# One block of value matmuls for each key tile, instead of one for each query half

## What was changed

`values` no longer takes a half: it runs both halves, eight matmuls, in one go, and signals `s_pv` after them. It is called once for each tile, behind head `VALUES_AT = 1` of the following tile. The one wait for the evacuated `psO` stays ahead of the first block of a group's first tile. The last tile's two halves already followed each other.

```diff
+VALUES_AT = 1
...
-            def values(n, hg, t, h):
-
-                if h == 0:
-                    pe.wait_ge(s_exp, n * UNITS + G * (t + 1))
-                for g in range(G):
-                    last = mm(psO[32 * g:32 * g + 32, h * HALF:(h + 1) * HALF], V[:, hg, t, g, :],
-                              probs[:, (G * t + g) % 8, h * HALF:(h + 1) * HALF],
-                              start=(t == 0), stop=(t == T - 1), tile_position=(0, 32 * g))
-                if h == NH - 1:
-                    last.then_inc(s_pv, 1)
+            def values(n, hg, t):
+
+                pe.wait_ge(s_exp, n * UNITS + G * (t + 1))
+                for h in range(NH):
+                    for g in range(G):
+                        last = mm(psO[32 * g:32 * g + 32, h * HALF:(h + 1) * HALF], V[:, hg, t, g, :],
+                                  probs[:, (G * t + g) % 8, h * HALF:(h + 1) * HALF],
+                                  start=(t == 0), stop=(t == T - 1), tile_position=(0, 32 * g))
+                last.then_inc(s_pv, 1)
...
-                    if g % 2 == 1:
+                    if g == VALUES_AT:
                         if t == 0 and not first:
-                            values(n - 1, 1 - hg, T - 1, g // 2)
+                            values(n - 1, 1 - hg, T - 1)
                         elif t >= 1:
-                            if t == 1 and g == 1 and not first:
+                            if t == 1 and not first:
                                 pe.wait_ge(s_oev, n)
-                            values(n, hg, t - 1, g // 2)
+                            values(n, hg, t - 1)
                     beside(u, 2)
...
-            for h in range(NH):
-                values(N_GROUPS - 1, 1, T - 1, h)
+            values(N_GROUPS - 1, 1, T - 1)
```

## The program it belongs to

```python
dots = jnp.einsum('bhid,bhjd->bhij', q, k) * SCALE          # head size 64
attn = jax.nn.softmax(dots + conv[:, dist][None], axis=-1)  # bias by clipped distance
out = jnp.einsum('bhij,bhjd->bhid', attn, v)                # v has 16 columns for each head
x = x + _layernorm(out.transpose(0, 2, 1, 3).reshape(b, n, h * dv) @ W_out + b_out)
```

## The kernel as it stood

| what | before |
|---|---|
| median of 3 runs (lowest to highest) | 1077.19 us (1076.42 to 1080.09) |
| span of the profiled execution (its own time) | 1074.6 us (among the runs above the nearest is 1076.42) |
| TensorE busy | 901.3 us (84%) |
| VectorE busy | 729.9 us (68%) |
| ScalarE busy | 537.8 us (50%) |
| value matmuls (line 1132), 1024 records | 137.7 us busy, 11% of the chain that ended last |
| granted TensorE clock from 140 to 790 us | 0.98 to 1.00 of full speed |

### Its profile

One profiled execution on the slowest core, in us unless ns is written; L12 is line 12 of the kernel. 1 busy time (PEld: TensorE's weight loads), 2 busy tenths in 40 slices (PEclk: granted clock), 3 DMA queues, 4 the chain that ended last, 5 costly groups with the idle time before them and its releaser, 6 DMA issues.

```text
span 1074.6 us, 17688 instructions
## 1 busy us (share of the span) xinstructions
PE 901.3 (84%) x6329; PEld 431.3 (40%) x6329; DVE 729.9 (68%) x1679; ACT 537.8 (50%) x783; POOL 322.3 (30%) x308
## 2 busy tenths in 40 slices
PE   2117589899999989999988999999998868999784
PEld 1001233333334334334334433434454546775453
DVE  7319678768676867746867876685039747886886
ACT  2213264373474373364446348336664536877542
POOL 7013000010012036510232721203731373443663
PEclk9559799999999999999999999999999989999997
DMA  3594421020020003002001201000020013420611
GB/s 70 66 197 139 170 69 38 1 46 15 2 59 2 1 20 99 1 2 60 1 23 34 53 2 37 22 2 22 13 59 1 6 31 109 134 70 26 173 33 32
DMA packets 51458, 52.11 MB, mean 48 GB/s; under 512 B 7665, under 2 KB 38184, under 8 KB 51378
## 3 DMA queue, kind: packets, MB, share of 16 engines
q1 hardware_dynamic: 46002, 46.34, 17.2%
q0 software_dynamic: 5376, 4.70, 1.5%
HBM read 20.92 MB, written 18.11 MB: 36 GB/s over the span
## 4 chain that ended last, share of the span: by engine, by line
PE 56%; DVE 22%; DMA 7%; issue 6%; ACT 5%; POOL 3%; SPq 0%; DVEq 0%; another core or an unknown queue 0%; ACTq 0%; POOLq 0%
PE psO L1132 11%; PE psM L1083 10%; DVE mxh L1460 9%; PE psS L1156 8%; PE psS L1157 8%; DMA ext_dram<-ext 5%; DVE probs L1604 2%; ACT probs L851 2%; PE psO L1203 2%; DVE V L1613 2%; PE psO L1205 2%; PE psO L1204 2%; PE psS L1161 1%; PE psS L1203 1%; PE psS L1160 1%
## 5 line engine op out<-in xcount | busy, mean ns | idle before, releaser
L851 ACT ACTIVATE probs<-psS 128x1024 f32<-128x1024 f32 x256 | 261.0, 1024 | 265.4 <-PE psS L1161 205.7
L1460 DVE TENSOR_REDUCE mxh<-psM 128x1 f32<-128x512 f32 x480 | 313.8, 687 | 64.2 <-PE psM L1086 38.2
L1156 PE MATMUL psS<-Q,K 128*128 128x512 f16 x512 | 195.8, 382 | 5.3 <-ACT probs L851 2.3
L1083 PE MATMUL psM<-K,Q 128*128 128x512 f16 x480 | 181.5, 386 | 18.9 <-DVE mxh L1460 6.2
L1157 PE MATMUL psS<-Q,K 128*128 128x512 f16 x512 | 195.2, 381 | 0.0
L1132 PE MATMUL psO<-probs,V 128*32 128x512 f32 x1024 | 137.7, 611 | 0.1
L614 POOL TENSOR_TENSOR rstd<-vare,mhalf 128x8 f32<-128x8 f32 (+1 forms) x24 | 34.8, 1451 | 324.0 <-DVE vare L1341 307.2
L1083 PEld LDWEIGHTS psM<-K,Q 128*128 128x128 f16 x480 | 46.0, 97 | 142.6 <-DVE mxh L1460 113.8
L693 POOL DMA_INDIRECT xg_dram<-xf,slot x64 | 63.9, 999 | 88.5 <-DVE mine L1560 51.6
L1156 PEld LDWEIGHTS psS<-Q,K 128*128 128x128 f16 x512 | 50.3, 98 | 95.0 <-ACT probs L851 42.5
L1613 DVE SCALAR_TENSOR_TENSOR V<-V,psS 128x512 f32<-128x512 f32 x64 | 43.5, 685 | 62.8 <-ACT V L916 48.6
(11 more groups left out here) (238 smaller groups left out, 1721.8 us busy)
## 6 DMA issues: line engine op xcount, KB each, us to landing
xs<-in_L_attn_x_dram SPq DMA_DIRECT2D x8, 512.0 KB, 4.1
Q<-Q SPq DMA_DIRECT2D x16, 256.0 KB, 4.9
K<-K SPq DMA_DIRECT2D x16, 256.0 KB, 4.7
K<-KL SPq DMA_DIRECT2D x16, 256.0 KB, 4.5
y_dram<-xf SPq DMA_DIRECT2D x8, 512.0 KB, 4.9
xg_dram<-xf SPq DMA_DIRECT2D x5, 512.0 KB, 4.4
K<-xg_dram SPq DMA_DIRECT2D x8, 320.0 KB, 3.6
ext_dram<-ext SPq DMA_DIRECT2D x2, 1104.0 KB
```

The costliest lines, as they stand in the source:

```text
L851: nc.scalar.activation(probs[:, u % 8, :], psS[u % 2][:], ACT.Exp, scale=SCALE).then_inc(s_exp, 1)
L1083: last = mm(dst, Q1[:, hd, qt * P:(qt + 1) * P], K1[:, hd, h * HALF:(h + 1) * HALF], start=True, stop=not pieces)
L1156: mm(dst[:, cols], K1[:, hd, kt], Q1[:, hd, cols], start=True, stop=False)
L1460: v.tensor_reduce(mxh[:, g * T + qt, h:h + 1], src, AX_X, ALU.max).then_inc(free, 1)
```

## Timing with the edit

The kernel now needs 1.2% more time.

The changed kernel takes 1090.3 us (median of 4 runs, 1090.2 to 1090.96), against 1076.8 us for the kernel before beside it. The ratio is 1.0119, 95% interval 1.0095 to 1.0143: 1.2% slower, some 13 us. The profiled execution itself took 1090.96 us, its span is 1089.2 us; the granted TensorE clock is 0.946 over the span (0.950 before) and 0.98 to 1.00 in the attention groups, as before, so the clock is not the cause.

What follows compares the result with a forecast made beforehand. TensorE and VectorE were taken as almost level, with casts and exponentials pacing a group's first units. Tiles with maxima level and 2 us off the others gave 1077.2 - 2 = 1075 us, range 1065 to 1086.

Steps and rivals of the forecast that it cites:

- TensorE saves 0.2 us for each pair that is joined, 13 us at most: On TensorE, 63 of 127 entries and exits of value blocks go, 0.2 us each: 13 us at most.
- The tiles with maxima come out level, within 5 us: The 35 tiles with maxima were to end between 0.15 us better and 0.15 us worse each: within 5 us.
- 1.45 us of starving: At the double block, VectorE would starve about 1.45 us once a tile instead of 0.65 twice.
- fuller banks at the block's start: In tiles with maxima, fuller banks when the double block starts would give back perhaps 0.3 us.
- In the first eight units the pace is set by casts and exponentials, so little is kept, 0.05 to 0.1 us a tile: In a group's first eight units TensorE does not set the pace; tiles without maxima gain 0.05 to 0.1 us each.
- 29 joined blocks outside the tiles with maxima: The 29 tiles without maxima were to gain 0.05 to 0.1 us each, 2 us in all.
- The strongest way to the slower side: VectorE starts late after the double block, TensorE waits for banks: 10 us less 2, 1085 us; slower by over 0.3%: 0.30.

## Afterwards

### Why the prediction was wrong

The main cause of the 13 us: the second block of values, 1.0 us of TensorE's time at the fourth head of a tile, lay in time that TensorE had to spare there, because VectorE (in the tiles with maxima, 2 to 6 of every group but the last) or ScalarE (in the first tile of most groups) set the pace. Joined to the first block it starves that engine for longer at one end and leaves TensorE waiting for it at the other. With the blocks joined only in the 35 tiles with maxima the kernel took 1.0057 times its time (1.0034 to 1.0080), joined only in all other tiles 1.0048 times (1.0028 to 1.0068): the loss is two losses of like size. In the tiles with maxima, kernels with quicker reductions show the cause. In the first tile it is shown for four of the eight groups; the last group lost as much there by another chain of waits.

- **TensorE saves 0.2 us for each pair that is joined, 13 us at most: right.** The value matmuls were busy for 124.2 us instead of 137.7, and a joined pair took 0.23 us less than two single blocks. None of it reached the end.
- **The tiles with maxima come out level, within 5 us: wrong.** This step counted VectorE's idle time only. Its size was right: 1.45 us of starving forecast, 1.53 and 1.29 measured. What it left out is TensorE's side. It took 0.3 us back for fuller banks at the block's start, and did not ask what comes to stand together where a block is taken out. At the fourth head of most of these tiles three blocks of maxima now follow each other through two banks, and TensorE waits for VectorE to empty one. These tiles lost 0.19 us each by the median, 8.4 us in all in the profiled execution. With reductions of 422 ns instead of 687, over half of the columns, joining in these tiles still cost 0.21 us a tile, and the trace shows a wait of 0.41 us at that place against a saving of 0.23. With reductions of 225 ns, over an eighth of the columns, the wait was 0.21 us and the loss was gone (0.00 by the median; 1023.3 us against 1024.5). Two kernels that differ in the values' placing alone and change from a loss to level as VectorE gets quicker show that VectorE is the cause here, not the long block. The six tiles in which only two blocks of maxima follow each other bear this out: with reductions of 225 ns they gained 0.24 us each by joining, the whole of the saving, and the 24 with three gained nothing (0.03).
- **In the first eight units the pace is set by casts and exponentials, so little is kept, 0.05 to 0.1 us a tile: the premise was right, the sign was wrong.** This is the step that failed most plainly. ScalarE had no pause in the first tile, and TensorE had no lead over it: the product that it needed next came just in time. After the change ScalarE waited 0.83 us for the product behind the double block, and the first tile got longer by 0.85 or 0.86 us in four of the eight groups. The first group, whose values start one tile later, shows the same in its second tile (a wait of 0.80 us, 0.85 us longer). Where either was otherwise, the block cost nothing. In the second tile of the four groups ScalarE was as busy, but TensorE was ahead, and the tile kept its length (0.00). In the first tile of two other groups ScalarE had a pause of 1.55 us just behind, and the tile got 0.12 us shorter. In the last group, without casts, the first tile lost 0.83 us because ScalarE waited that much longer for transposes behind the block. All first tiles together lost 4.3 us. With two units cleared of casts in the first tile, so that ScalarE could catch up, the same double block made that tile 0.14 us shorter in the four groups, instead of 0.86 longer, and 0.9 shorter in the two others. The step also counted 29 joined blocks outside the tiles with maxima; 63 less 35 is 28, which changes nothing.
- **The strongest way to the slower side was 1085 us: half right.** It named the uneven supply of VectorE and the wait for the bank, 0.3 us a tile, which is near the 0.26 us measured where only these tiles were joined. It still took 2 us off for the tiles without maxima, where the change lost some 5 us when made in them alone, and so it ended 5 us short of the 1090.3 measured.

What stays open: the tiles with maxima differ among themselves by their place in the group (0.13 to 0.38 us, nearly the same in all groups). The number of maxima that stand side by side explains part of it; the rest is not explained. Nor is the 0.85 us that one tile of the first group lost whatever the length of a reduction.

### What to carry to other kernels

Before joining two pieces of work of the leading engine, look in the timeline at both ends: which engine has neither a pause nor its next input ready while the longer piece runs, since its wait is then lost in full, and what comes to stand together where the piece is taken away, since it may have been the time in which a buffer was emptied. A piece that lies in slack costs nothing where it is; moved to a place without slack it costs its length (here it was lost in the first tile of four groups and was free in their second tile, where TensorE had a lead), and the saved overhead of 0.2 us is small against 0.8 us of delay. Two buffers hide a consumer only for a steady supply, so the count of back-to-back uses between two long pieces matters as much as the average rate.

### What the runs showed of the hardware

- Halving the columns of a reduction from 512 to 256 took it from 687 to 422 ns, an eighth (64) took 225 ns: about 1.03 ns a column, and 160 ns that do not depend on the columns (687 - 512 x 1.03).
- Of the 42.0 us by which the span fell with reductions over 256 columns (1074.6 to 1032.6 us), 15.6 lay ahead of the first exponential, where reductions have nothing else beside them; it was not expected that a kernel whose VectorE is busy for 68% would gain 4.6% from reductions that are 0.27 us shorter each.
- Two banks and a reduction of only 225 ns still made a third block of maxima wait 0.21 us. The last matmul into the bank started at 324.57 us, the reduction that reads it at 324.83, and the next matmul into the bank at 325.11. So 0.26 us pass ahead of the reduction, and a quicker one does not shorten them: with reductions of 422 ns they are the same 0.26 us (332.39 to 332.65), and the next matmul started at 333.13.
